# Moving the backward product behind four base chunks, and three stages of a tower kernel onto other engines

## The chip, the cores and the metric

The kernel runs on one core of a Trainium2 chip. The metric is the device time of one execution in microseconds (us); for the kernel before it is the median of 3 runs. The core has a matrix engine (TensorE, PE in the profile; its weight loads are PEld), a vector engine (VectorE, DVE), an activation engine (ScalarE, ACT), a general engine (GpSimd, POOL) and a queue engine (SyncE, SP), and 16 DMA engines that move data between the memory and the core.

## The reference

The reference makes 64 tiles of 128 x 1024 from a state-space kernel, and passes each through two residual blocks:

```python
h = tok(log_dt, Lambda, x, 1024)            # (64, 128, 1024): a sum of 64 decaying waves per row
h = h + attn(layernorm(h))                  # autocorrelation
h = h + ffn(layernorm(h))                   # base matrix plus 8 mixed low-rank experts

# attn, per row of 1024
f = rfft(x); corr = irfft(f * conj(f))
weights, delay = top_k(corr, 6)             # 6 = int(log 1024)
out = sum_k softmax(weights)[k] * x[(i + delay[k]) % 1024]

# ffn, per tile
base = x @ W_org.T                          # 1024 x 1024
coeffs = softmax((mean(x) @ Wq.T) @ lora_keys.T / sqrt(128))
h = x @ lora_down[e]                        # 8 experts of rank 64 = 512 columns
out = base + sum_e coeffs[e] * (h[e] @ lora_up[e])
```

The correlation of a real row is symmetric, so the kernel looks for lag 0 and for the three best lags of one half, and adds the mirrored lags 1024 - k for two of them.

## The kernel before

The program has two parts. The first (up to about 274 us) makes the 64 tiles and stores them in memory as `k_rows`. The second, the function `tower`, is what the change touches. It is a software pipeline over the 64 tiles: a step works on several tiles at once, `off` 4 to -1 (the tile whose statistics are taken is four ahead of the tile whose base product runs). `steps` writes out the first and last steps and puts two steps in a hardware loop. Every engine runs its own list in program order, with semaphores between them (`upto(engine, name, r, u, off)` waits until `name` was counted for that tile); there is no planner, the order is as written.

What one step does, by engine:

- **ScalarE**: squares of the spectrum `sq` (L890), the rounded half `ph` hi of the power (L900), the normalized tile `xn` (L907), the scaled expert activations `hs` (L914) and their rounded half `hh` hi (L919), the rounded half `fh` hi of the folded tile (L925), the copy `osb` of the backward product's second half (L929), then `rows`: a Copy over `kt` that sums each row (L878) and a Square that sums squares (L880), then `x2n` (L947), the exponentials of the correlation weights (L951), the first term of the gathered sum (L958), and the eight copies of the transposed tile `xT` (L968).
- **VectorE**: the output row (L1014), the power `pw` (L1025), three sums of gathered rows (L1002 for slot 2, L1002 for slot 0, L1006 for slot 1, which writes `x2`), `ph` lo (L1037), the even half of the fold (L1040 to L1047), `hh` lo (L1052), the second layernorm's statistics (L985 to L991), the correlation `cb` (L1060, L1061) with its maxima and lags up to `vals_ready` (L1063 to L1083), `fh` lo (L1086), the weights `wfac` (L1092 to L1101), `xT` lo (L1117) and the scores.
- **GpSimd**: the odd half of the fold (L835 to L842), `n2` (L845, L847), `scale1`, which turns the row sums into the first layernorm's mean, variance and scale (L812 to L821), then the five row numbers `idx` = lag + row base (L857), three indirect gathers (L862) and two accumulating ones for the mirrored lags (L867), each of the last two after the plain gather of its slot has landed.
- **TensorE**: forward transform (L1160), the mean (L1191), the down product (L1136), two of the eight base chunks (L1143), the backward transform (L1168), the other six chunks, the transposes of `x2n` (L1174), the low-rank product (L1151).
- **SyncE** issues, in this order in a step: the load of `kt`, the store of the output, the transpose of `ph` into `pT`, the two writes of `k_twice` (from which the gathers read), the transpose of `hh` into `hT`, the transpose of `fh` into `foT`, the load of `kb`. Each waits for its own semaphore, and what stands behind waits with it.

`gb` has one buffer per slot, so the gathers of a tile wait for `x2_ready` of the tile before, and for `vals_ready` of their own.

## Time and profile before

| | |
|---|---|
| median of 3 runs | 2282.54 us |
| lowest and highest | 2275.8 and 2284.3 us |
| the profiled execution | 2288.44 us |
| its span, first to last instruction | 2286.6 us |
| mean granted TensorE clock | 0.931 |
| busy, share of the span | PE 83%, PEld 46%, DVE 67%, ACT 50%, POOL 37% |
| DMA | 461.94 MB, mean 202 GB/s |

The span has 32704 instructions. The busy shares are averages over the first part, the pipeline's filling and the 60-odd steps of it, and these have different limits; the rows below are mostly of one step in the steady part.

### The profile page before, as it was taken

How to read it: one execution, taken by the hardware profiler on the slowest of the kernel's cores; microseconds unless marked ns; L12 is line 12 of the kernel's file. 1: busy time of each engine (PE TensorE's matmuls, PEld its weight loads, DVE VectorE, ACT ScalarE, POOL GpSimd, SP SyncE). 2: the span in 40 equal slices, each digit the busy share in tenths (PEclk: the TensorE clock that was granted, in tenths of full speed). 3: DMA queues.
4: the chain of work that ended last, by engine and by line, in shares of the span. 5: the costliest groups of instructions: out<-in, count | busy, mean ns of one | idle time of the engine just before them, and what ended most of it. 6: DMA issues, size and time to landing. Idle time of an engine off the chain costs nothing.

```text
span 2286.6 us, 32704 instructions
## 1 busy us (share of the span) xinstructions
PE 1888.1 (83%) x9620; PEld 1041.2 (46%) x9620; DVE 1542.7 (67%) x3264; ACT 1133.6 (50%) x3163; POOL 852.3 (37%) x1044
## 2 busy tenths in 40 slices
PE   0477427888888998899888999888898998889889
PEld 0355314444444444444444444444444444444444
DVE  8999555666666666667666666666666666666662
ACT  6799644444444444444444444444444444444432
POOL 3000044344444444444444444344434443444431
PEclk9988758999999999999999999999999999999999
DMA  5377777888878878778888787787887878877873
GB/s 206 104 226 222 225 211 200 207 206 194 205 212 212 205 209 212 198 206 208 208 213 220 202 213 215 207 197 190 213 214 206 211 213 206 208 193 208 209 181 84
DMA packets 388361, 461.94 MB, mean 202 GB/s; under 512 B 280560, under 2 KB 280944, under 8 KB 388208
## 3 DMA queue, kind: packets, MB, share of 16 engines
q1 hardware_dynamic: 342256, 293.86, 46.8%
q0 software_dynamic: 46080, 167.79, 29.6%
q8 instruction: 10, 0.16, 0.0%
q14 instruction: 15, 0.12, 0.0%
HBM read 260.25 MB, written 134.22 MB: 173 GB/s over the span
## 4 chain that ended last, share of the span: by engine, by line
PE 38%; DMA 21%; DVE 11%; DVEq 6%; issue 4%; POOL 3%; ACT 3%; POOLq 0%; SPq 0%; ACTq 0%
PE acc L1143 17%; DMA pT<-ph 11%; PE acc L1151 10%; DMA gb<-k_twice,idx 9%; PE fe L1160 5%; PE fe L1168 5%; DVE part_sum L1002 4%; DVEq L1042 2%; POOL gb L862 2%; ACT sq L890 2%; PE tr L1174 2%; DVE ph L1037 1%; DVEq L1003 1%; POOL idx L857 1%; DVEq L1055 1%
## 5 line engine op out<-in xcount | busy, mean ns | idle before, releaser
L1143 PE MATMUL acc<-w,xT 128*128 128x512 f16 x3072 | 725.4, 395 | 0.0
L1143 PEld LDWEIGHTS acc<-w,xT 128*128 128x128 f16 x3072 | 314.1, 102 | 384.3 <-issue 54.6
L867 POOL DMA_INDIRECT gb<-k_twice,idx x128 | 203.3, 1588 | 380.4 <-DMA gb<-k_twice,idx 365.9
L1151 PE MATMUL acc<-u,hT 128*128 128x512 f16 x1536 | 342.0, 379 | 0.0
L1136 PE MATMUL hps<-d,xT 128*128 128x512 f16 x1536 | 341.8, 379 | 0.0
L1168 PE MATMUL fe<-inv,pT 128*128 128x258 f16 x768 | 140.1, 354 | 217.9 <-DMA pT<-ph 217.9
L1117 DVE TENSOR_TENSOR xT<-tr,xT 128x512 f16<-128x512 f32 x128 | 88.5, 692 | 243.7 <-ACT xT L968 243.7
L890 ACT ACTIVATE sq<-fe 128x1024 f32<-128x1024 f32 x64 | 65.5, 1024 | 345.0 <-PE fe L1160 345.0
L862 POOL DMA_INDIRECT gb<-k_twice,idx x192 | 197.3, 1027 | 92.3 <-POOL idx L857 52.1
L1136 PEld LDWEIGHTS hps<-d,xT 128*128 128x128 f16 x1536 | 150.9, 101 | 166.3
L1151 PEld LDWEIGHTS acc<-u,hT 128*128 128x128 f16 x1536 | 150.3, 98 | 167.0
L1160 PE MATMUL fe<-fwd,foT 128*128 128x256 f16 x1536 | 184.7, 279 | 48.4 <-DMA foT<-fh 48.4
L1168 PEld LDWEIGHTS fe<-inv,pT 128*128 128x128 f16 x768 | 89.1, 121 | 273.0 <-issue 247.2
L1002 DVE SCALAR_TENSOR_TENSOR part_sum<-gb,wfac,part_sum 128x1024 f32<-128x1024 f32 x128 | 171.1, 1336 | 37.0 <-DMA gb<-k_twice,idx 36.9
L583 PE MATMUL ps_k<-wav,wp 128*128 128x256 f32 x512 | 136.6, 433 | 71.5 <-DVE wp L567 71.5
L1160 PEld LDWEIGHTS fe<-fwd,foT 128*128 128x128 f16 x1536 | 153.0, 100 | 83.5 <-issue 50.1
L845 POOL TENSOR_TENSOR n<-c,mhalf 128x1 f32<-128x1 f32 x64 | 36.3, 568 | 401.6 <-DVEq L992 401.6
L914 ACT ACTIVATE hs<-hps,coef 128x64 f32<-128x64 f32 x512 | 112.0, 330 | 134.1 <-PE hps L1136 89.8
L968 ACT ACTIVATE xT<-tr 128x128 f16<-128x128 f32 x512 | 133.2, 291 | 58.4 <-PE tr L1174 58.4
L1014 DVE SCALAR_TENSOR_TENSOR x<-acc,scale,x 128x1024 f32<-128x1024 f32 x64 | 82.1, 1283 | 114.3 <-PE acc L1151 114.3
L583 PEld LDWEIGHTS ps_k<-wav,wp 128*128 128x128 f32 x512 | 111.5, 221 | 96.3 <-ACT kst L523 40.8
L958 ACT ACTIVATE part_sum<-kb,wfac 128x1024 f32<-128x1024 f32 x64 | 79.4, 1241 | 139.4 <-issue 75.1
(191 smaller groups left out, 2821.5 us busy)
## 6 DMA issues: line engine op xcount, KB each, us to landing
k_twice<-kt SPq DMA_DIRECT2D x128, 512.0 KB, 3.9
k_rows<-kst SPq DMA_DIRECT2D x64, 512.0 KB, 6.4
kt<-k_rows SPq DMA_DIRECT2D x64, 512.0 KB, 8.4
kb<-k_rows SPq DMA_DIRECT2D x64, 512.0 KB, 6.5
out<-x SPq DMA_DIRECT2D x64, 512.0 KB, 6.3
gb<-k_twice,idx POOLq DMA_INDIRECT x320, 8.7
wa<-in_w_re SPq DMA_DIRECT2D x16, 256.0 KB, 2.8
wb<-in_w_im SPq DMA_DIRECT2D x16, 256.0 KB, 3.0
```

Of the source, the lines that this page charges most:

```text
L583: last = nc.tensor.matmul(ps[:, j, q * PART:(q + 1) * PART], wp[:, u, j, 2 * q:2 * q + 2].rearrange("p a c -> p (a c)"), wav[:, u, j], sta ...
L862: G.indirect_dma_start(gb[:, s], None, twice[u % 2], bass.IndirectOffsetOnAxis(ap=idx[:, s:s + 1], axis=0)).then_inc(gathered[s], 16)
L867: G.indirect_dma_start(gb[:, s], None, twice[u % 2], bass.IndirectOffsetOnAxis(ap=idx[:, 3 + s:4 + s], axis=0), compute_op=ALU.add).then_i ...
L890: A(sq[:, :, :], fe[:, :, :], ACT.Square, scale=1.0 / 32).then_inc(S["sq_done"], 1)
L914: last = A(hs[:, e * R:(e + 1) * R], hps[:, e * R:(e + 1) * R], ACT.Copy, scale=coef[:, e:e + 1])
L968: last = A(xT[:, t, 0, c], tr[:, b, (c % 4) * P:(c % 4 + 1) * P], ACT.Copy, accum_out=xsum[:, c:c + 1])
L1002: stt(part_sum[:, :], gb[:, s], wf[:, t, s:s + 1], part_sum[:, :], ALU.mult, ALU.add)
L1136: m = mm(hps[:, :], x[:, a, c], d16[:, b, c], start=first, stop=last)
L1143: m = mm(acc[:, o], x[:, a, c], w16[:, b, c, o * 512:(o + 1) * 512], start=c == 0 and (a, b) == (0, 0), stop=False, skip_group_check=True)
L1151: m = mm(acc[:, o], hT[:, a, c], u16[:, b, c, o * 512:(o + 1) * 512], start=False, stop=c == RC - 1 and a == 1, skip_group_check=True)
L1160: m = mm(fe[:, part // 2, (part % 2) * Q:(part % 2 + 1) * Q], foT[:, a, 2 * part + c], fwd[:, b, 2 * part + c], start=c == 0 and (a, b) == ...
L1168: m = mm(fe[:, part, 0:MS], pT[:, a, 2 * part + c], inv[:, b, 2 * part + c], start=c == 0 and (a, b) == (0, 0), stop=c == 1 and a == 1)
```

## The change

- The four constants of `per` go; `eps` and two `rowbase` columns (float, base 1 and base 1023) come, so `const_ready` counts 5.
- GpSimd's three small operations on the first layernorm's row sums go; ScalarE makes the mean with a Copy and the variance plus epsilon with an Identity, both 128 x 1, between and behind the two sweeps. `rows` for tile +4 moves from behind `osb` to ahead of it.
- On GpSimd `scale1` moves ahead of `n2`, and the addition that made `idx` goes: VectorE's two last `tensor_scalar` operations add the row base themselves and write `lag`, which the gathers read.
- On VectorE `ph` lo moves ahead of the sum for slot 2, and `fh` lo from behind `vals_ready` to ahead of `cb`.
- On TensorE the backward transform runs after four base chunks instead of two, and the first of four low-rank chunks before the transposes of `x2n`.

```diff
             def scale1(r, u, off):
                 a = (u + off) % 2
-                upto(pool, "row_sum", r, u, off)
-                G.tensor_tensor(c1[:, a, 1:2], rows1[:, 0:1], per[:, 0:1], ALU.mult).then_inc(S["mean1"], 1)
-                upto(pool, "row_squares", r, u, off)
-                G.tensor_tensor(share[:, :], rows1[:, 1:2], per[:, 1:2], ALU.mult).then_inc(S["share1"], 1)
-                upto(pool, "share1", r, u, off)
-                G.tensor_tensor(c1[:, a, 0:1], share[:, :], per[:, 2:3], ALU.add).then_inc(S["stats1"], 1)
                 upto(pool, "stats1", r, u, off)
...
-                    G.tensor_tensor(idx[:, :], lag[:, :], rowbase[:, :].broadcast_to([P, LAGS]), ALU.add)\
-                        .then_inc(S["idx_ready"], 1)
-                    upto(pool, "idx_ready", r, u, 2)
                     pool.sem_inc(may_gather, 1)
                     for s in range(GATHERS):
                         G.indirect_dma_start(gb[:, s], None, twice[u % 2],
-                                             bass.IndirectOffsetOnAxis(ap=idx[:, s:s + 1], axis=0)).then_inc(gathered[s], 16)
+                                             bass.IndirectOffsetOnAxis(ap=lag[:, s:s + 1], axis=0)).then_inc(gathered[s], 16)
...
                 A(swept[:, :], kt[:, a], ACT.Copy, accum_out=rows1[:, 0:1]).then_inc(S["row_sum"], 1)
+                upto(act, "row_sum", r, u, off)
+                A(c1[:, a, 1:2], rows1[:, 0:1], ACT.Copy, scale=-1.0 / L).then_inc(S["mean1"], 1)
                 upto(act, "mean1", r, u, off)
                 A(swept[:, :], kt[:, a], ACT.Square, bias=c1[:, a, 1:2], accum_out=rows1[:, 1:2])\
                     .then_inc(S["row_squares"], 1)
+                upto(act, "row_squares", r, u, off)
+                A(c1[:, a, 0:1], rows1[:, 1:2], ACT.Identity, scale=1.0 / L, bias=eps[:, :]).then_inc(S["stats1"], 1)
...
+                if has(r, u, 2):
+                    upto(dve, "p_hi", r, u, 2)
+                    V.tensor_tensor(ph[:, 1], pw[:, :], ph[:, 0], ALU.subtract).then_inc(S["p_lo"], 1)
                 if has(r, u, 1):
                     upto(dve, "acc0_done", r, u, 1)
                     gather_sum(r, u, 2)
...
+                if has(r, u, 3):
+                    upto(dve, "fold_hi", r, u, 3)
+                    V.tensor_tensor(fh[:, 1], fo[:, :, :].rearrange("p a b -> p (a b)"), fh[:, 0], ALU.subtract)\
+                        .then_inc(S["fold_lo"], 1)
                 if has(r, u, 2):
 
                     upto(dve, "o_copied", r, u, 2)
...
-                    ts(lag[:, 3:5], pick[:, 0, 0:2], -1.0, float(L - 1), ALU.mult, ALU.add)
-                    dve.drain()
-                    ts(lag[:, 0:3], pick[:, 0, 0:3], 1.0, None, ALU.add)
+                    ts(lag[:, 3:5], pick[:, 0, 0:2], -1.0, rowbase[:, 1:2], ALU.mult, ALU.add)
+                    dve.drain()
+                    ts(lag[:, 0:3], pick[:, 0, 0:3], rowbase[:, 0:1], None, ALU.add)
                     dve.drain().then_inc(S["vals_ready"], 1)
...
                 if has(r, u, 0):
-                    upto(pe, "h_turned", r, u, 0, 16)
-                    for c in range(RC):
-                        if at(r, u, 0):
-                            pe.wait_ge(up_lo, 1)
-                        m = lora_up([c])
-                    m.then_inc(S["acc_done"], 1)
-            BACK_AT = 2
+                    lora_up(range(1, RC)).then_inc(S["acc_done"], 1)
+            BACK_AT = 4
```

The lines of the kernel after are a few lower: L1143 is L1139 there, L1168 is L1164, L1174 is L1170, L1151 is L1147.

TensorE, one whole step just behind the hardware loop, before:

```order
L1160 MATMUL fe<-fwd,foT 128x256 x24
L1191 MATMUL mean<-sc,mean_of 128x8
L1136 MATMUL hps<-d,xT 128x512 x24
L1143 MATMUL acc<-w,xT 128x512 x12
L1168 MATMUL fe<-inv,pT 128x258 x12
L1143 MATMUL acc<-w,xT 128x512 x36
L1174 MATMUL tr<-ident,x2n 128x128 x8
L1151 MATMUL acc<-u,hT 128x512 x24
```

The same step after:

```order
L1156 MATMUL fe<-fwd,foT 128x256 x24
L1187 MATMUL mean<-sc,mean_of 128x8
L1132 MATMUL hps<-d,xT 128x512 x24
L1139 MATMUL acc<-w,xT 128x512 x24
L1164 MATMUL fe<-inv,pT 128x258 x12
L1139 MATMUL acc<-w,xT 128x512 x24
L1147 MATMUL acc<-u,hT 128x512 x6
L1170 MATMUL tr<-ident,x2n 128x128 x8
L1147 MATMUL acc<-u,hT 128x512 x18
```

Twelve matmuls of the base product moved from behind the backward product (the one that reads `pT`) to ahead of it, and six of the low-rank product, which read `hT`, ahead of the transposes.

VectorE, from the sum that writes `x2` to the start of the maxima, before:

```order
L1006 SCALAR_TENSOR_TENSOR x<-gb,wfac,part_sum 128x1024
L985 BN_STATS st<-x 128x6
L986 BN_STATS st<-x 128x6
L988 BN_AGGR mv<-st 128x2
L978 TENSOR_SCALAR c<-mv 128x1 x2
L1060 TENSOR_TENSOR cb<-fe,osb 128x257
L1061 TENSOR_TENSOR cb<-fe,osb 128x256
L1063 MAX best<-cb 128x8
```

And after:

```order
L1002 SCALAR_TENSOR_TENSOR x<-gb,wfac,part_sum 128x1024
L981 BN_STATS st<-x 128x6
L982 BN_STATS st<-x 128x6
L984 BN_AGGR mv<-st 128x2
L974 TENSOR_SCALAR c<-mv 128x1 x2
L1055 TENSOR_TENSOR fh<-fo,fh 128x1024
L1060 TENSOR_TENSOR cb<-fe,osb 128x257
L1061 TENSOR_TENSOR cb<-fe,osb 128x256
L1063 MAX best<-cb 128x8
```

The subtraction that writes `fh` lo now stands between `x2` and the correlation, from which the lags and so the gathers come.

ScalarE, from the rounded half of the fold to `x2n`, before:

```order
L925 ACTIVATE fh<-fo 128x1024
L929 ACTIVATE osb<-fe 128x257
L878 ACTIVATE swept,rows<-kt 128x1024
L880 ACTIVATE swept,rows<-kt,c 128x1024
L947 ACTIVATE x2n<-x,n 128x1024
```

And after:

```order
L921 ACTIVATE fh<-fo 128x1024
L868 ACTIVATE swept,rows<-kt 128x1024
L870 ACTIVATE c<-rows 128x1
L872 ACTIVATE swept,rows<-kt,c 128x1024
L875 ACTIVATE c<-rows,eps 128x1
L927 ACTIVATE osb<-fe 128x257
L943 ACTIVATE x2n<-x,n 128x1024
```

The two sweeps and two small operations now run before the copy of the backward product instead of after it.

## Rows read from the trace of the kernel before

**Rows 1.** The page: busy time and share of the span of each engine.

```profile
PE 1888.1 (83%) x9620; PEld 1041.2 (46%) x9620; DVE 1542.7 (67%) x3264; ACT 1133.6 (50%) x3163; POOL 852.3 (37%) x1044
```

**Rows 2.** Waits of TensorE: us in total, times, longest us.

```profile
PE fe L1168 <- DMA pT<-ph: 217.9, 64, 19.5
```

**Rows 3.** Chain of waits, 684 to 716 us: start us, us, what.

```profile
689.15 0.87 PE tr L1174 x8
690.02 5.18 PE acc L1151 x24
695.20 2.63 PE fe L1160 x24
...
699.75 1.19 DVE part_sum L1002
...
702.17 6.97 DMA pT<-ph
...
709.28 2.24 PE fe L1168 x12
```

**Rows 4.** Timeline, 684 to 717 us: start us, us, engine, what [idle before].

```profile
684.63 1.23 DVE L1086 TENSOR_TENSOR fh<-fo,fh 128x1024 f16<-128x1024 f32 x1
684.71 1.20 POOL L857 TENSOR_TENSOR idx<-lag,rowbase 128x5 uint32<-128x5 uint32 x1
686.74 1.08 POOL L862 DMA_INDIRECT gb<-k_twice,idx  x1 [0.83 <-POOL idx L857]
...
695.18 1.57 POOL L867 DMA_INDIRECT gb<-k_twice,idx  x1 [4.85 <-DMA gb<-k_twice,idx]
...
705.73 1.06 ACT L925 ACTIVATE fh<-fo 128x1024 f16<-128x1024 f32 x1
...
708.17 1.28 DVE L1006 SCALAR_TENSOR_TENSOR x<-gb,wfac,part_sum 128x1024 f32<-128x1024 f32 x1 [0.57 <-DMA gb<-k_twice,idx]
...
710.42 2.22 SPq L772 DMA_TRANSPOSE hT<-hh  x1
...
711.90 1.05 ACT L878 ACTIVATE swept<-kt 128x1024 f16<-128x1024 f32 x1
...
712.03 0.43 DVE L1060 TENSOR_TENSOR cb<-fe,osb 128x257 f32<-128x257 f32 x1 [0.63 <-ACT osb L929]
...
713.34 1.15 ACT L880 ACTIVATE swept<-kt,c 128x1024 f16<-128x1024 f32 x1 [0.30 <-POOL c L812]
...
716.01 1.23 DVE L1086 TENSOR_TENSOR fh<-fo,fh 128x1024 f16<-128x1024 f32 x1
```

**Rows 5.** Tile gb: instructions, durations in ns, and DMA flight times.

```profile
L1006 DVE SCALAR_TENSOR_TENSOR x<-gb,wfac,part_sum x64: 1275/1280/1286, 343.5 to 2248.4; 128x1024 f32<-128x1024 f32 x64
...
DMA to landing us min/median/max: 4.6/8.8/10.9
```

**Rows 6.** Waits of VectorE: us in total, times, longest us.

```profile
DVE cb L1060 <- ACT osb L929: 30.8, 36, 2.3
...
DVE x L1006 <- DMA gb<-k_twice,idx: 5.1, 13, 0.6
```

**Rows 7.** Line L857: duration in ns min/median/max, first and last start.

```profile
L857 POOL TENSOR_TENSOR idx<-lag,rowbase x64: 193/1197/1198, 321.5 to 2230.1; 128x5 uint32<-128x5 uint32 x64
```

**Rows 8.** Stretches of one step: us, busy PE, PEld, DVE, ACT, POOL; PEclk, DMA share, GB/s.

```profile
684.50:686.00 1.50, 1.50 (x9) 0.68 (x8) 1.37 (x3) 0.39 (x2) 1.33 (x2) 1.00 0.00 0
686.00:689.00 3.00, 3.00 (x16) 1.39 (x15) 0.73 (x5) 1.24 (x1) 1.96 (x2) 1.00 0.70 131
...
692.00:695.00 3.00, 3.00 (x15) 1.37 (x14) 1.09 (x3) 0.29 (x3) 0.00 (x0) 1.00 1.01 395
...
710.00:713.00 3.00, 3.00 (x12) 1.51 (x10) 2.11 (x8) 1.39 (x3) 0.76 (x2) 0.50 0.94 345
...
684.50:715.20 30.70, 27.16 (x142) 14.38 (x141) 19.57 (x46) 13.57 (x40) 12.10 (x16) 0.94 0.83 205
```

**Rows 9.** Tile hT: flight times of its transpose.

```profile
DMA to landing us min/median/max: 3.1/4.6/5.3
```

More of the change, by code:

```diff
@@ L639, in tower @@
         rows1 = sb("rows1", [P, 2])
-        share = sb("share", [P, 1])
-        per = sb("per", [P, 3])
+        eps = sb("eps", [P, 1])
         st2 = sb("st2", [P, 12])
@@ L802, in _ @@
             G.memset(mhalf[:, :], -0.5).then_inc(const_ready, 1)
-            G.memset(per[:, 0:1], -1.0 / L).then_inc(const_ready, 1)
-            G.memset(per[:, 1:2], 1.0 / L).then_inc(const_ready, 1)
-            G.memset(per[:, 2:3], LN_EPS).then_inc(const_ready, 1)
-            G.iota(rowbase[:, :], [[0, 1]], base=0, channel_multiplier=ROW).then_inc(const_ready, 1)
-            pool.wait_ge(const_ready, 6)
+            G.memset(eps[:, :], LN_EPS).then_inc(const_ready, 1)
+            G.iota(rowbase[:, 0:1], [[0, 1]], base=1, channel_multiplier=ROW,
+                   allow_small_or_imprecise_dtypes=True).then_inc(const_ready, 1)
+            G.iota(rowbase[:, 1:2], [[0, 1]], base=L - 1, channel_multiplier=ROW,
+                   allow_small_or_imprecise_dtypes=True).then_inc(const_ready, 1)
+            pool.wait_ge(const_ready, 5)
             def scale1(r, u, off):
                 a = (u + off) % 2
-                upto(pool, "row_sum", r, u, off)
-                G.tensor_tensor(c1[:, a, 1:2], rows1[:, 0:1], per[:, 0:1], ALU.mult).then_inc(S["mean1"], 1)
-                upto(pool, "row_squares", r, u, off)
-                G.tensor_tensor(share[:, :], rows1[:, 1:2], per[:, 1:2], ALU.mult).then_inc(S["share1"], 1)
-                upto(pool, "share1", r, u, off)
-                G.tensor_tensor(c1[:, a, 0:1], share[:, :], per[:, 2:3], ALU.add).then_inc(S["stats1"], 1)
                 upto(pool, "stats1", r, u, off)
@@ L842, in step @@
                     G.tensor_tensor(fo[:, 3], lo, hi, ALU.add).then_inc(S["fold_odd"], 1)
+                if has(r, u, 4):
+                    scale1(r, u, 4)
                 if has(r, u, 1):
@@ L847, in step @@
                     G.tensor_tensor(n2[:, 1:2], c2[:, 1:2], n2[:, 0:1], ALU.mult).then_inc(S["norm2"], 1)
-                if has(r, u, 4):
-                    scale1(r, u, 4)
                 if has(r, u, 2):
@@ L925, in step @@
                     A(fh[:, 0], fo[:, :, :].rearrange("p a b -> p (a b)"), ACT.Copy).then_inc(S["fold_hi"], 1)
+                if has(r, u, 4):
+                    rows(r, u, 4)
                 if has(r, u, 2):
@@ L939, in step @@
                     A(u16[:, 0], up_st[:, :, :], ACT.Copy, scale=scale[:, 2:3]).then_inc(up_hi, 1)
-                if has(r, u, 4):
-                    rows(r, u, 4)
                 if has(r, u, 1):
@@ L980, in _ @@
             stt = V.scalar_tensor_tensor
-            dve.wait_ge(const_ready, 6)
+            dve.wait_ge(const_ready, 5)
             def stats(src, st_, mv_, c_, name):
@@ L1034, in step @@
                     ts(coef[:, :], ex8[:, :], soft[:, 3:4]).then_inc(S["coef_ready"], 1)
-                if has(r, u, 2):
-                    upto(dve, "p_hi", r, u, 2)
-                    V.tensor_tensor(ph[:, 1], pw[:, :], ph[:, 0], ALU.subtract).then_inc(S["p_lo"], 1)
                 if has(r, u, 3):
@@ L1079, in step @@
                     V.copy_predicated(pick[:, :, 2], own[:, 1:2].broadcast_to([P, 2]), best[:, :, 1])
-                    ts(lag[:, 3:5], pick[:, 0, 0:2], -1.0, float(L - 1), ALU.mult, ALU.add)
+                    ts(lag[:, 3:5], pick[:, 0, 0:2], -1.0, rowbase[:, 1:2], ALU.mult, ALU.add)
                     dve.drain()
-                    ts(lag[:, 0:3], pick[:, 0, 0:3], 1.0, None, ALU.add)
+                    ts(lag[:, 0:3], pick[:, 0, 0:3], rowbase[:, 0:1], None, ALU.add)
                     dve.drain().then_inc(S["vals_ready"], 1)
-                if has(r, u, 3):
-                    upto(dve, "fold_hi", r, u, 3)
-                    V.tensor_tensor(fh[:, 1], fo[:, :, :].rearrange("p a b -> p (a b)"), fh[:, 0], ALU.subtract)\
-                        .then_inc(S["fold_lo"], 1)
                 if has(r, u, 2):
@@ L1177, in _ @@
             tr_flat = tr[:, :, :].rearrange("p a b -> p (a b)")
-            pe.wait_ge(const_ready, 6)
+            pe.wait_ge(const_ready, 5)
             def step(r, u):
@@ L1204, in step @@
                     base(x, range(BACK_AT, IC)).then_inc(S["base_done"], 1)
+                if has(r, u, 0):
+                    if at(r, u, 0):
+                        pe.wait_ge(up_lo, 1)
+                    upto(pe, "h_turned", r, u, 0, 16)
+                    lora_up(range(0, 1))
                 if has(r, u, 1):
```

8 lines of the change are left out of this document (4 added, 4 removed).

## The prediction

> **What bounds the kernel now.** I read the page first: TensorE is the busiest engine, 83% of the span [rows 1]. Then its waits: nearly all the idle time in the steady part stands before the backward product, for `pT`, 217.9 us over 64 tiles, 3.4 us in each [rows 2]. The chain of waits says how that wait comes about: forward product (695.20 + 2.63 = 697.83), square, power, then the sum for slot 2 (699.75), which has nothing to do with the power, then `ph` lo, the transpose (issued 702.17, 6.97 us), the backward product at 709.28, and from there TensorE without a pause to the next forward product [rows 3]. That is the first loop; it has 3.4 us of idleness in it.
>
> The timeline of the same step shows a second loop [rows 4]. The lags are ready just before `fh` lo starts (684.63). GpSimd adds the row base, the first gather starts at 686.74, the first accumulating one at 695.18 when its slot has landed, and `x2` at 708.17 waited 0.57 us for it. Behind `x2` VectorE does the statistics, then `cb` (712.03), then the lags, and `fh` lo starts again at 716.01. 708.17 - 684.63 = 23.5 us for the gathers, 716.01 - 708.17 = 7.8 us for VectorE, 31.4 us for the step. The mean step is (2248.4 - 343.5) / 63 = 30.24 us, from the first and last `x2` [rows 5]. The second loop is nearly as tight as the first: `x2` waited for a gather in 13 of 64 steps, never over 0.6 us, and `cb` for `osb` 30.8 / 64 = 0.5 us a step [rows 6]. So what the first loop gives back, the second takes after a fraction of a microsecond, unless it gets shorter too.
>
> **The change, part by part.**
>
> *Backward product later.* Twelve matmuls at 5.18 / 24 = 0.216 us are 2.6 us of work that fills the wait. In the step of the rows TensorE is busy 27.16 us, part of it below full clock (mean 0.94) [rows 8]; so this loop alone would allow about 27.3 us. `ph` lo ahead of the sum takes 1.19 us out of the 697.83 to 702.17, so `pT` is issued 3.1 us behind the forward product; with 6.97 us of flight it is there at 10.1, and TensorE reaches the backward product after a down product and four chunks, 48 x 0.216 = 10.4 us. No wait is left there, and no loss in VectorE's new wait for `ph` hi (half the elements of the sweep at 711.90, so some 0.6 us): behind it stands the sum for slot 2, which waits for its gather.
>
> *First low-rank chunk ahead of the transposes.* It needs `hT`, issued 2.25 us after `x2` starts (710.42 - 708.17) and 4.6 us in flight [rows 4, 9]: 6.9 us behind `x2`. From there to the next forward product's end: 5.18 + 0.87 + 2.63 = 8.7 us, so 15.6; from that end to the next `x2` 708.17 - 697.83 = 10.3 us. Together 25.9 us: under 27.3, no bound.
>
> *Row base on VectorE.* The addition took 1.20 us and goes. Bounds: 0.19 us, its shortest time [rows 7], and 2.1 us, all that lies between the lags and the first gather. I take 1.2: the 0.83 us behind it is bracketed as wait for that addition but ends in issuing work that stays. The 1.20 itself is odd for 128 x 5 numbers: it runs beside `fh` lo on VectorE (684.63 to 685.86) and ends with it, and alone it takes 0.19 [rows 4, 7]. The Trainium skill (GPSIMD Engine Reference, Specifications) says GpSimd shares its SBUF interfaces with VectorE and contends with instructions that have two SBUF inputs; the trace agrees. By that rule the move is not free: `fh` lo now stands where GpSimd computes `n2`, up to 1.0 us later. That delays `x2n` only, and the transposes that read it now stand behind the first low-rank chunk, at 6.9 + 1.3 = 8.2 us behind `x2`; the statistics are done at 3.2 (712.03 - 708.17 less the wait of 0.63), two small operations of which one can stretch to 1.2 and a sweep like that at 711.90 make it about 7. It costs nothing.
>
> *`fh` lo ahead of `cb`.* 1.23 us on VectorE inside the gather loop, between `x2` and the lags. Bounds: 0 if `cb` would have waited for `osb` anyway, and 1.23. I take 1.2, since the backward product is no longer late (below). What it buys: `foT` is issued right behind `hT`, and its transfer is over when the gathers begin. Before, it was issued just ahead of them, and the DMA engines go from 0.00 in 684.5 to 686 to 0.70 in 686 to 689, with the first gather issued at 686.74 only, and stand at 1.01 in 692 to 695 [rows 8]: the gathers' time is the time of full DMA engines. Bounds of what they gain: 0, and 3 x 0.70 = 2.1 us. I take 0.7.
>
> *`cb`'s wait for `osb`* (0.5 us a step) goes for the most part, since the backward product ends about 13 us behind the forward one and `x2` starts behind 10.3 or later: 0.4, bounds 0 and 0.5. *VectorE late at `x2`*: in 51 of 64 steps the gather was there first, by little; with `ph` lo and TensorE early VectorE comes in time: 0.2, bounds 0 and 0.6.
>
> *Statistics on ScalarE ahead of `osb`.* Two sweeps of 1.05 and 1.15 us, and between and behind them the read of the sum and a small activation: the gap between them, 713.34 - 712.95 = 0.39 us, holds the read, a GpSimd operation and two hand-offs, and I take 0.45 for each. About 3.1 us from the end of `fh` hi, 706.79, to 709.9 [rows 4]. `osb` is then needed 3.2 + 1.2 = 4.4 us behind `x2`, at 712.6. Cover 2.7 us; cost nothing. Three waits between ScalarE and GpSimd go, off the path.
>
> *Sum.* On the gather loop: -1.2 - 0.7 - 0.4 - 0.2 + 1.2 = -1.3 us a step, 28.9 us in place of 30.24; TensorE then idles some 1.5 us, waiting for `hT`. Over 62 steps 81 us. Filling, first part and last tile stay. The profiled execution has 2288.4 us, 5.9 over the median of the runs, a quarter of a percent; from it 2207, from the median 2202. I say 2200.
>
> Clock: behind the wait for `pT` the granted clock falls, 0.50 in 710 to 713 [rows 8], that is the lower of its levels, 1.2 GHz, after TensorE had stood still. With shorter gaps this goes, but TensorE is off the path then; it is no term.
>
> **Rivals.**
>
> *A: the gathers get much shorter and TensorE is the bound.* For it: most of a gather's 8.8 us is queueing, since the quickest took 4.6 [rows 5]. Against: five gathers and four large copies stay in the same 20 us. If they lose 1.6 us more, the step is TensorE's, 27.3 to 27.5: 2.8 x 62 = 174 us, 2109. The Trainium skill (DMA: Bandwidth & Descriptors, Anatomy of one DMA) gives 2.0 us plus bytes / 436e3 for a DMA issued by GpSimd, an estimate of 3.2 us for 0.5 MB; by that the gather loop would be far from binding before and after, and this rival certain. The trace disagrees: 8.8 us in the median, at a DMA share of 1.
>
> *B: the gathers land no earlier, and `fh` lo is paid.* If the DMA engines' throughput sets the landing whatever starts it, the 1.2 us of `fh` lo less the 0.4 and 0.2 stay: +0.6 x 62 = 37, less a little, 2310 to 2320. It decides where the landing gains less than 0.6 us a step. For: share 1.01. Against: the engines stand idle just ahead of `foT` [rows 8], so its work can move into that hole.
>
> *C: no change that shows.* Landing earlier by about 0.6: 2271 to 2294.
>
> **How the numbers follow.** The forecast case (2146 to 2250, its own range: 0.5 to 2.2 us a step) 0.70; A 0.12; B 0.10; C 0.08. A measurement of this kernel tells 0.5% (11 us) from no change: faster 0.82, same 0.08, slower 0.10. The range leaves out most of B, half of C and most of A: 2135 to 2262.
>
> **What would show it.** In the profile after: the step from the first and last `x2`; under 1 us a step for TensorE's wait for `pT`, and a new one of 1 to 2 us before the first low-rank chunk, for `hT`; `x2` waiting for a gather in most steps; the first gather about 0.9 us behind the lags; `cb` 4.4 us behind `x2`; no wait of `cb` for `osb`. I am wrong if TensorE has no idle time left (A), if the time from the lags to the last gather's landing is still 22 to 23 us (B), or if `osb` comes late because ScalarE is still in its sweeps.

## The result, and the profile after

The kernel after takes 2362.59 us (median of 4 runs, 2347.1 to 2407.83) where the one before takes 2279.94 (4 runs, 2275.8 to 2284.3): a ratio of 1.034, interval 1.0274 to 1.0405. The ratio leaves out the longest run of the kernel after. The change makes the kernel 3.4% slower; 2200 us was predicted, with a range of 2135 to 2262. The profiled execution has 2356.32 us, its span 2354.3, its mean granted TensorE clock 0.917.

The page of the kernel after, busy time by engine, and then the first entries of the chain that ended last, by line:

```profile
PE 1869.1 (79%) x9620; PEld 1031.4 (44%) x9620; DVE 1498.4 (64%) x3264; ACT 1160.2 (49%) x3291; POOL 805.7 (34%) x787
...
DMA pT<-ph 26%; PE acc L1139 14%; PE acc L1147 13%; PE fe L1156 6%; DMA gb<-k_twice,lag 5%; PE fe L1164 5%; ACT sq L886 2%; PE tr L1170 2%; DVE pw L1021 2%; DVE ph L1025 2%; ACT ph L896 1%; PE hps L1132 1%; POOL gb L852 0%; DVE x L1002 0%; DVE fh L1055 0%
```

TensorE has as many matmuls as in [rows 1] and less of the span. The transfer of `pT` alone is 26% of the chain. The waits of the kernel after (us in total, times, longest us) say the same:

```profile
PE fe L1164 <- DMA pT<-ph: 309.0, 60, 18.5
DVE x L1002 <- DMA gb<-k_twice,lag: 183.3, 47, 12.3
DVE part_sum L998 <- DMA gb<-k_twice,lag: 147.5, 75, 4.6
```

The wait for `pT`, which four base chunks were to cover, grew from 217.9 us [rows 2] to 309.0. `x2` waited 5.1 us in all for its gather [rows 6] and now waits 183.3, up to 12.3 at once. A stall of 12 us against a longest of 0.6 before is no queue that grew a little. Flight here is the time from the issue of a DMA to its landing. The flight times of the two tiles, gb first and then pT, and ahead of them gb's first and last `x2`:

```profile
L1002 DVE SCALAR_TENSOR_TENSOR x<-gb,wfac,part_sum x64: 1277/1284/1287, 339.8 to 2318.0; 128x1024 f32<-128x1024 f32 x64
...
DMA to landing us min/median/max: 4.4/9.2/20.8
...
DMA to landing us min/median/max: 3.1/9.2/19.9
```

And those of tile pT in the kernel before:

```profile
DMA to landing us min/median/max: 3.1/5.7/7.0
```

The step is (2318.0 - 339.8) / 63 = 31.40 us, 1.2 more than the 30.24 of [rows 5]. The maxima say most: a gather of up to 20.8 us where the longest was 10.9, a `pT` of up to 19.9 where it was 7.0. Taking the 63 steps one by one, from `x2` to `x2`, splits them into two kinds: 36 short ones with a mean of 28.08 us (none over 29.1) and 27 long ones with a mean of 35.83 us (30.8 to 40.4, all but two over 33). A step over 30.7 us is called long from here on. Before, the 59 middle steps lie between 28.7 and 31.5 us. So the mean is one that no step has: more than half the steps are faster than the forecast step of 28.9, and the others cost 7.8 us more each.

A short step in the kernel after, timeline (start us, us, engine, what, idle before):

```profile
1268.78 1.07 POOL L852 DMA_INDIRECT gb<-k_twice,lag  x1 [4.79 <-DVEq L1083]
...
1275.54 0.36 SPq L751 DMA_DIRECT2D out<-x  x1
...
1278.08 1.55 POOL L857 DMA_INDIRECT gb<-k_twice,lag  x1 [2.11 <-DMA gb<-k_twice,lag]
...
1279.02 1.43 SPq L756 DMA_TRANSPOSE pT<-ph  x1
...
1287.31 1.28 DVE L1002 SCALAR_TENSOR_TENSOR x<-gb,wfac,part_sum 128x1024 f32<-128x1024 f32 x1 [0.52 <-DMA gb<-k_twice,lag]
...
1288.29 1.55 PE L1164 MATMUL fe<-inv,pT 128*128 128x258 f16 x12 [2.16 <-DMA pT<-ph]
```

And the long step just ahead of it:

```profile
1233.44 1.05 POOL L852 DMA_INDIRECT gb<-k_twice,lag  x1 [4.78 <-DVEq L1083]
...
1242.66 1.99 POOL L857 DMA_INDIRECT gb<-k_twice,lag  x1 [2.23 <-DMA gb<-k_twice,lag]
1243.31 2.06 SPq L756 DMA_TRANSPOSE pT<-ph  x1
...
1258.43 2.74 PE L1164 MATMUL fe<-inv,pT 128*128 128x258 f16 x12 [7.95 <-DMA pT<-ph]
1259.34 1.28 DVE L1002 SCALAR_TENSOR_TENSOR x<-gb,wfac,part_sum 128x1024 f32<-128x1024 f32 x1 [5.34 <-DMA gb<-k_twice,lag]
```

The same things are issued in the same order: five gathers, the output store, the transposing DMA of `pT`. In the short step the transpose comes 10.24 us behind the first gather and flies 9.1 us, in the long one 9.87 us behind and 15.0 us. The last gather, issued 0.65 us ahead of the transpose, suffers with it. The chain of waits has it as one link in either step (start us, us, what), the long step first:

```profile
1242.66 16.57 DMA gb<-k_twice,lag
...
1278.08 9.12 DMA gb<-k_twice,lag
```

Before, the same `pT` was issued 702.17 - 686.74 = 15.4 us behind the first gather [rows 3, 4] and flew 3.1 to 7.0 us.

The distance to the first gather hardly differs between the two steps. The distance to the *last* gather does: the transpose is issued 1243.31 - 1242.66 = 0.65 us behind it in the long step, 1279.02 - 1278.08 = 0.94 us in the short one. Taken over all steps this splits them without exception. In the 27 long steps `pT` is issued at most 0.86 us behind the last gather (in five of them ahead of it), and flies 11.9 us or more. In the short steps that have a `pT` it is issued 0.91 us or more behind, and flies at most 9.5 us.

What the DMA engines do in the long step (stretch, us, busy PE, PEld, DVE, ACT, POOL; PEclk, DMA share, GB/s):

```profile
1243.40:1250.00 6.60, 6.60 (x32) 3.02 (x31) 3.92 (x7) 2.39 (x10) 5.27 (x4) 1.00 1.19 216
1250.00:1255.00 5.00, 0.48 (x3) 0.00 (x0) 1.98 (x2) 3.92 (x8) 0.76 (x2) 1.00 1.05 85
1255.00:1259.30 4.30, 0.87 (x5) 0.65 (x6) 0.00 (x0) 0.00 (x0) 0.00 (x0) 0.55 0.18 34
```

For 5 us the share is 1.05, as in the full stretch of [rows 8], but only 85 GB/s move where 395 moved there: the engines hold packets and bring little through. So it is not a queue of more bytes. In the last stretch the mean granted clock is 0.55, near the lower of its two levels (1.2 and 2.4 GHz), after TensorE had stood still: the backward product takes 2.74 us instead of 1.55, a further 1.2 us of the long step.

**Theory.** The transposing DMA (`pT`, `foT`) and GpSimd's indirect gathers slow each other when both are in flight. `ph` lo ahead of the sum brings `pT` from about 15 us behind the first gather to about 10, into the two accumulating gathers. T in the quoted expectations is this theory, in some of them in a narrower form that wants the output store and the first accumulating gather in flight; the rivals are that the output store, beside which `pT` now flies, is its partner; that the accumulation is; that plain crowding of the DMA engines is enough; and that the loss lies in another part of the change.

### The profile page after: what moved, and what is told of

Same layout as the page of the kernel before. It is cut to its first block, busy times and chain, and to the rows that moved or that the text cites. A ratio compares the mean times of both kernels' runs of the same rounds, so it can differ in the third digit from the quotient of the medians.

```text
span 2354.3 us, 32576 instructions
## 1 busy us (share of the span) xinstructions
PE 1869.1 (79%) x9620; PEld 1031.4 (44%) x9620; DVE 1498.4 (64%) x3264; ACT 1160.2 (49%) x3291; POOL 805.7 (34%) x787
## 2 busy tenths in 40 slices
DMA packets 388360, 461.93 MB, mean 196 GB/s; under 512 B 280560, under 2 KB 280944, under 8 KB 388208
## 4 chain that ended last, share of the span: by engine, by line
PE 41%; DMA 32%; DVE 5%; ACT 4%; issue 2%; DVEq 1%; POOL 0%; SPq 0%; ACTq 0%; POOLq 0%
DMA pT<-ph 26%; PE acc L1139 14%; PE acc L1147 13%; PE fe L1156 6%; DMA gb<-k_twice,lag 5%; PE fe L1164 5%; ACT sq L886 2%; PE tr L1170 2%; DVE pw L1021 2%; DVE ph L1025 2%; ACT ph L896 1%; PE hps L1132 1%; POOL gb L852 0%; DVE x L1002 0%; DVE fh L1055 0%
## 5 line engine op out<-in xcount | busy, mean ns | idle before, releaser
L1139 PE MATMUL acc<-w,xT 128*128 128x512 f16 x3072 | 716.8, 392 | 0.0
L1139 PEld LDWEIGHTS acc<-w,xT 128*128 128x128 f16 x3072 | 310.5, 101 | 377.3 <-issue 43.0
L1164 PE MATMUL fe<-inv,pT 128*128 128x258 f16 x768 | 132.8, 341 | 309.2 <-DMA pT<-ph 309.0
L1147 PE MATMUL acc<-u,hT 128*128 128x512 f16 x1536 | 352.4, 379 | 0.3 <-DMA hT<-hh 0.2
L852 POOL DMA_INDIRECT gb<-k_twice,lag x192 | 190.0, 989 | 344.4 <-DVEq L1083 296.6
L857 POOL DMA_INDIRECT gb<-k_twice,lag x128 | 213.8, 1671 | 273.2 <-DMA gb<-k_twice,lag 259.1
L998 DVE SCALAR_TENSOR_TENSOR part_sum<-gb,wfac,part_sum 128x1024 f32<-128x1024 f32 x128 | 181.7, 1420 | 147.7 <-DMA gb<-k_twice,lag 147.5
L1164 PEld LDWEIGHTS fe<-inv,pT 128*128 128x128 f16 x768 | 86.5, 118 | 361.9 <-issue 338.0
L1147 PEld LDWEIGHTS acc<-u,hT 128*128 128x128 f16 x1536 | 149.8, 98 | 168.3 <-DMA hT<-hh 2.7
L1002 DVE SCALAR_TENSOR_TENSOR x<-gb,wfac,part_sum 128x1024 f32<-128x1024 f32 x64 | 82.1, 1284 | 183.5 <-DMA gb<-k_twice,lag 183.3
L927 ACT ACTIVATE osb<-fe 128x257 f32<-128x257 f32 x64 | 24.7, 385 | 236.6 <-PE fe L1164 236.0
L943 ACT ACTIVATE x2n<-x,n 128x1024 f32<-128x1024 f32 x64 | 79.4, 1241 | 124.7 <-POOL n L842 124.7
```

The lines of the kernel that those rows point to most:

```text
L852: G.indirect_dma_start(gb[:, s], None, twice[u % 2], bass.IndirectOffsetOnAxis(ap=lag[:, s:s + 1], axis=0)).then_inc(gathered[s], 16)
L857: G.indirect_dma_start(gb[:, s], None, twice[u % 2], bass.IndirectOffsetOnAxis(ap=lag[:, 3 + s:4 + s], axis=0), compute_op=ALU.add).then_i ...
L998: stt(part_sum[:, :], gb[:, s], wf[:, t, s:s + 1], part_sum[:, :], ALU.mult, ALU.add)
L1139: m = mm(acc[:, o], x[:, a, c], w16[:, b, c, o * 512:(o + 1) * 512], start=c == 0 and (a, b) == (0, 0), stop=False, skip_group_check=True)
L1147: m = mm(acc[:, o], hT[:, a, c], u16[:, b, c, o * 512:(o + 1) * 512], start=False, stop=c == RC - 1 and a == 1, skip_group_check=True)
L1164: m = mm(fe[:, part, 0:MS], pT[:, a, 2 * part + c], inv[:, b, 2 * part + c], start=c == 0 and (a, b) == (0, 0), stop=c == 1 and a == 1)
```

## The experiments

Times are medians; where there is a ratio, the kernel was timed in rounds beside the one before on the same chip. Steps are taken as above.

### `ph` lo back behind the sum for slot 2

```diff
-                if has(r, u, 2):
-                    upto(dve, "p_hi", r, u, 2)
-                    V.tensor_tensor(ph[:, 1], pw[:, :], ph[:, 0], ALU.subtract).then_inc(S["p_lo"], 1)
                 if has(r, u, 1):
                     upto(dve, "acc0_done", r, u, 1)
                     gather_sum(r, u, 2)
...
+                if has(r, u, 2):
+                    upto(dve, "p_hi", r, u, 2)
+                    V.tensor_tensor(ph[:, 1], pw[:, :], ph[:, 0], ALU.subtract).then_inc(S["p_lo"], 1)
```

> The kernel after with one part undone: the subtraction that writes ph lo stands behind the sum for slot 2 and the coefficients again. Theory T (the transpose of the power collides): in the kernel after the step lasts 27 to 29 us in 35 of 63 steps and 31 to 40 us in the others, and of the 28 long ones 27 have the pT transpose issued less than 10.5 us behind the first gather, while the output store and the first accumulating gather are still in flight. The old place makes the transpose wait for the third gather's landing (9.6 us) and then some 2.5 us, so it is issued at about 12; the long steps go, the step is about 28.3 us, the time 2180 to 2205 us. Rival D (density: the shorter step leaves the DMA engines no slack, whatever the order): long steps stay at about the same share, 2330 to 2370 us.

Measured: 2176.15 us, ratio 0.9519 (0.9493 to 0.9545), a little under the expected 2180 to 2205. The mean step is 28.54 us and none is long. `pT` is issued 15.5 us behind the first gather, as before the change and later than the 12 us that was expected, and at least 3.1 us behind the last. Waits, and flight times of tile pT:

```profile
PE fe L1164 <- DMA pT<-ph: 150.3, 59, 18.6
...
DMA to landing us min/median/max: 3.1/4.1/6.4
```

One subtraction of 0.7 us, put one place later, takes 186 us off the kernel. The rest of the change is worth having: 4.8% under the kernel before.

### Everything as in the kernel after, but the transpose held until the output store has landed

```diff
+                    if has(r, u, -1):
+                        sp.wait_ge(out_stored[tm], store_need)
...
                     sp.dma_start(pT[:, :, :, :].rearrange("p a c h -> p (a c) h"),
```

> The kernel after, with ph lo early as it is, but the issue of the pT transpose also waits until the output store issued just ahead of it has landed (one more wait on SyncE). In the short steps the store lands 15.5 to 16.5 us behind the first gather and pT lands at 19.5 anyway. Theory T: the transpose no longer runs beside the store and the first accumulating gather; no long steps, 28.3 to 29 us a step, 2185 to 2230 us. Rival D: long steps stay. Rival P (what makes the long steps is only that TensorE gets pT at a bad moment, the transfers themselves are harmless): the step gets longer by the hold, all steps near 30 or more.

Measured: 2158.81 us, ratio 0.9438 (0.9413 to 0.9462), under the expected 2185 to 2230. The mean step is 28.29 us and only the first of the 63 is long (31.4); that one has no store to wait for, its transpose is issued 1.5 us ahead of the last gather and flies 12.9 us. The timeline of a later step, and the flight times of tile pT:

```profile
1228.06 1.07 POOL L855 DMA_INDIRECT gb<-k_twice,lag  x1 [4.79 <-DVEq L1086]
...
1234.81 0.36 SPq L752 DMA_DIRECT2D out<-x  x1
1239.58 1.54 POOL L860 DMA_INDIRECT gb<-k_twice,lag  x1 [4.76 <-issue]
1244.61 1.24 SPq L759 DMA_TRANSPOSE pT<-ph  x1
1248.09 1.28 DVE L1005 SCALAR_TENSOR_TENSOR x<-gb,wfac,part_sum 128x1024 f32<-128x1024 f32 x1
1248.60 1.49 PE L1167 MATMUL fe<-inv,pT 128*128 128x258 f16 x12 [3.14 <-DMA pT<-ph]
...
DMA to landing us min/median/max: 3.1/3.5/12.9
```

The transpose starts 5 to 6 us later than in the kernel after and lands earlier: 1248.6, which is 20.5 us behind the first gather, against 24.9 in the long step shown above. With a wait *added* on the path, the kernel is 204 us faster than the kernel after. All other parts of the change stand here as there, so none of them makes the long steps without the early transpose. The store is not yet excluded as the partner.

### `pT` by a plain copy of the same bytes

```diff
-                    sp.dma_start(pT[:, :, :, :].rearrange("p a c h -> p (a c) h"),
-                                 ph[:, :, :].rearrange("p a f -> p (a f)"), transpose=True).then_inc(S["p_turned"], 16)
+                    sp.dma_start(pT[:, :, :, :].rearrange("p a c h -> p (a c h)"),
+                                 ph[:, :, :].rearrange("p a f -> p (a f)")).then_inc(S["p_turned"], 16)
```

> The kernel after, with pT filled by a plain copy of the same 0.25 MB from ph in place of the transposing transfer; the power is then not transposed, so the correlation, the lags and all behind them are those of another array. Issue time and order are those of the kernel after. Theory T in its narrow form (it is the transposing of 2-byte elements in 4096 pieces of 256 bytes that collides): no long steps, about 28 us each, 2180 to 2210 us. Rival Q (any transfer on SyncE's queue behind the store collides with the gathers): long steps stay, 2300 us or more.

Measured, one run: 2173.45 us (2180 to 2210 was expected), mean step 28.50, none long, with the copy issued where the kernel after issues its transpose (9.8 us behind the first gather). Its issues: size, and median us to landing:

```profile
pT<-ph SPq DMA_DIRECT2D x64, 256.0 KB, 8.8
```

A copy of 256 KB at that place takes 8.8 us, the price of a crowded stretch, and never more than 10.3, also where it is issued less than 0.9 us behind the last gather. Crowding alone makes no long step; the transpose does. The copy differs from it in two ways, though: it does not transpose, and it is not cut small. The kernel after moves 280560 packets of under 512 bytes, this one 214000, some 1000 fewer for each `pT` (so the 4096 pieces of the expectation are too many). No run copies the bytes in small pieces without transposing them.

### The last two gathers without accumulation

```diff
-                                             bass.IndirectOffsetOnAxis(ap=lag[:, 3 + s:4 + s], axis=0),
-                                             compute_op=ALU.add).then_inc(mirrored[s], 16)
+                                             bass.IndirectOffsetOnAxis(ap=lag[:, 3 + s:4 + s], axis=0)).then_inc(mirrored[s], 16)
```

> The kernel after, with the last two gathers plain in place of accumulating: they overwrite the first two, so the mirrored lags replace two of the direct ones in the sum. Same order, sizes and semaphores. Theory T with the accumulation as the partner of the transpose: the read of the destination goes, long steps go, 2180 to 2210 us. If the partner is any gather in flight (the queue that GpSimd fills), long steps stay, at 31 to 40 us in a third to a half of the steps.

Measured, one run: 2210.15 us. 16 of 63 steps are long, with a mean of 32.29 us and at most 33.55; 22 flights of `pT` are over 10 us, the longest 14.5. So the accumulation is not what it takes, but with it the long steps are more (27) and longer (35.83). The split by the last gather shows here too: all 22 of these flights have `pT` issued less than 0.6 us behind it or ahead of it, and the 30 that are issued 0.8 us or more behind fly at most 7.3 us.

### `ph` lo ahead of the sum as the only change to the kernel before

The kernel before with the lines of the first diff moved the other way.

> The kernel before with one part of the change alone: ph lo ahead of the sum for slot 2. Theory T says the collision needs the transpose to start while the output store and the first accumulating gather are in flight. In the kernel before, pT is issued 15 us behind the first gather; this part moves it 1.2 to 1.5 us ahead, to 13.5, still behind the store's landing (13 to 16): few or no long steps, and the step 0.5 to 1 us shorter because TensorE's wait for pT shrinks, 2225 to 2290 us. Rival S (this part does the harm whatever stands around it): long steps in a third or more, 2320 us or more.

Measured: 2306.31 us against 2278.22, ratio 1.0132 (1.0106 to 1.0159). This is slower than the expectation allowed (2225 to 2290), and faster than its rival did (2320 or more), so both missed. `pT` is issued 13.2 us behind the first gather on average, not 15.4, and 7 flights exceed 10 us, up to 14.0:

```profile
DVE x L1006 <- DMA gb<-k_twice,idx: 48.1, 29, 7.0
```

`x2`'s longest wait for a gather is 7.0 us, where it was 0.6 [rows 6]. So this part brings long flights by itself, whatever stands around it. Again all 7 have `pT` issued 0 to 0.82 us behind the last gather. They say nothing against the store as the partner, since it was still in flight in each of them. TensorE gains nothing from the earlier issue: the median flight of `pT` is 7.4 us where it was 5.7, and the wait for it 233.1 us in all where it was 217.9 [rows 2].

### The output store issued behind `pT`'s landing

```diff
-                if has(r, u, -1):
-                    sp.wait_ge(S["out_ready"], out_need)
-                    sp.dma_start(out_rows[bass.ds(rowm, H), :], x2[:, tm]).then_inc(out_stored[tm], 16)
...
+                if has(r, u, -1):
+                    if has(r, u, 2):
+                        sp.wait_ge(S["p_turned"], turned_need)
+                    sp.wait_ge(S["out_ready"], out_need)
+                    sp.dma_start(out_rows[bass.ds(rowm, H), :], x2[:, tm]).then_inc(out_stored[tm], 16)
```

> The kernel after, with the store of the output issued only after pT has landed, so that the early transpose runs beside the gathers and the tail of the kt load, and beside no store. If the transpose's partner in the collision is the gathers: pT's flight is over 12 us in a third or more of the steps, as in the kernel after. If the partner is the store: pT's flight is under 9.5 us in all of them, and the steps are alike at 28.5 to 31 us (the late store holds up x2 a little).

Measured, one run: 2510.72 us. No store is in flight beside the transpose, and yet 41 flights of `pT` are over 10 us, 24 of them over 12. Waits, and flight times of tile pT:

```profile
DVE x L1005 <- DMA out<-x: 330.7, 60, 10.8
PE fe L1167 <- DMA pT<-ph: 301.0, 58, 18.6
...
DMA to landing us min/median/max: 3.1/11.5/17.4
```

So the store is not needed. What is left beside the transpose are the gathers and the last 2 to 4 us of the load of `kt`; that the gathers are the partner is read from the split by the last one, which holds here as well: the 41 have `pT` issued at most 0.47 us behind it or ahead of it, and the 13 transposes issued 0.7 us or more behind it fly at most 8.0 us. (The time itself says less: the late store now holds up `x2`, 330.7 us, which is a price of this experiment and not of the change.)

### The other transpose: `fh` lo back behind the lags, with `pT` held

```diff
-                if has(r, u, 3):
-                    upto(dve, "fold_hi", r, u, 3)
-                    V.tensor_tensor(fh[:, 1], fo[:, :, :].rearrange("p a b -> p (a b)"), fh[:, 0], ALU.subtract)\
-                        .then_inc(S["fold_lo"], 1)
```

The same lines stand behind the two operations that write `lag`; the wait of the second experiment stays.

> The kernel with the held transpose (2159 us, 28.3 us a step), with fh lo behind the lags again. It sizes one term of my sum: fh lo ahead of cb costs 1.2 us on the way from x2 to the lags and buys 0.7 us or so in the gathers' time, since foT no longer stands in their way. By the prediction's terms the step is 0.5 us shorter here, 2125 to 2150 us. Rival F (the transposes foT and the gathers collide as pT does when fh lo is late, or the gathers' time grows by all of foT's transfer): 0.5 to 2 us longer a step, 2190 to 2280 us.

Measured: 2495.82 us, ratio 1.094 (1.091 to 1.097), mean step 33.87. The expectation by my terms, 2125 to 2150, fell; the rival that `foT` now meets the gathers was right, and larger than it said. Waits, and flight times of tile foT:

```profile
PE fe L1159 <- DMA foT<-fh: 408.0, 64, 33.8
...
DMA to landing us min/median/max: 6.8/10.1/11.2
```

### The same, with `foT` by a plain copy

```diff
-                    sp.dma_start(foT[:, :, :, :].rearrange("p a c h -> p (a c) h"),
-                                 fh[:, :, :].rearrange("p a f -> p (a f)"), transpose=True).then_inc(S["fold_turned"], 16)
+                    sp.dma_start(foT[:, :, :, :].rearrange("p a c h -> p (a c h)"),
+                                 fh[:, :, :].rearrange("p a f -> p (a f)")).then_inc(S["fold_turned"], 16)
```

> The kernel with the held pT and fh lo behind the lags (2496 us, 34.1 us a step, foT 10 us in flight beside the gathers), with foT filled by a plain copy of the same 0.5 MB from fh in place of the transposing transfer; the forward product then works on an untransposed array, and all behind it is of that. Theory T (transposing transfers and gathers in flight slow each other, whichever transpose it is): foT's flight falls to 3 to 6 us, the step to 28 to 30 us, 2150 to 2250 us. Rival W (foT comes late in the step merely because it is issued late): flight and step hardly change, over 2400 us.

Measured, one run: 2087.51 us, mean step 27.18. The issues of `foT`:

```profile
foT<-fh SPq DMA_DIRECT2D x64, 512.0 KB, 3.7
```

This is faster than the 2150 to 2250 that was expected. The same bytes at the same place fly 3.7 us as a copy and 10.1 as a transpose. The difference of the two kernels, 2495.82 - 2087.51 = 408 us, is 6.5 us a step for one flag.

### Row base on VectorE as the only change to the kernel before

```diff
-                    G.tensor_tensor(idx[:, :], lag[:, :], rowbase[:, :].broadcast_to([P, LAGS]), ALU.add)\
-                        .then_inc(S["idx_ready"], 1)
-                    upto(pool, "idx_ready", r, u, 2)
...
-                    ts(lag[:, 3:5], pick[:, 0, 0:2], -1.0, float(L - 1), ALU.mult, ALU.add)
+                    ts(lag[:, 3:5], pick[:, 0, 0:2], -1.0, rowbase[:, 1:2], ALU.mult, ALU.add)
...
-                    ts(lag[:, 0:3], pick[:, 0, 0:3], 1.0, None, ALU.add)
+                    ts(lag[:, 0:3], pick[:, 0, 0:3], rowbase[:, 0:1], None, ALU.add)
```

> The kernel before with one part alone: the row base written by VectorE, the addition on GpSimd left out. By the terms of my sum this takes 1.2 us a step off the gather loop; the first loop (through pT) still holds the step at about 30, so 2255 to 2280 us. Theory T: foT is issued about 1.4 us behind the lags and its 4096 small pieces now run beside the first gathers, which start 1.2 us earlier; foT's flight goes from 6 to about 10 us as with the held pT and fh lo late, and the forward product waits for it: slower, 2350 to 2500 us.

Measured: 2499.85 us against 2278.43, ratio 1.0974 (1.0945 to 1.1003): as large a loss as that of the late `fh` lo, from an edit that removes one small operation from the path. It is at the upper end of the theory's 2350 to 2500 us. Its timeline, and the flight times of tile foT:

```profile
1226.19 1.22 DVE L1085 TENSOR_TENSOR fh<-fo,fh 128x1024 f16<-128x1024 f32 x1
1227.01 1.35 POOL L861 DMA_INDIRECT gb<-k_twice,lag  x1 [1.19 <-DVEq L1082]
1227.51 1.32 SPq L777 DMA_TRANSPOSE foT<-fh  x1
...
1237.01 5.30 PE L1159 MATMUL fe<-fwd,foT 128*128 128x256 f16 x24 [4.91 <-DMA foT<-fh]
...
DMA to landing us min/median/max: 4.3/10.1/11.2
```

And the transpose in the kernel before, in the step of [rows 4]:

```profile
685.95 1.93 SPq L778 DMA_TRANSPOSE foT<-fh  x1
```

Before, `foT` is issued 0.8 us *ahead* of the first gather (686.74), and flies 4.3 to 6.8 us. Here the gather is 1.3 us earlier by the clock of the step and stands 0.5 us ahead of the transpose, which then flies 10.1 us in the median, and TensorE waits for it 383.8 us in all. The addition on GpSimd, slow because it ran beside `fh` lo, had kept the gather behind the transpose.

### What the other parts are worth

The row base back on GpSimd, with `pT` held:

```diff
+                    G.tensor_tensor(idx[:, :], lag[:, :], ibase[:, :].broadcast_to([P, LAGS]), ALU.add)\
+                        .then_inc(S["idx_ready"], 1)
+                    upto(pool, "idx_ready", r, u, 2)
```

> The kernel with the held transpose (2159 us, 28.3 us a step), with the row base added on GpSimd again (one 128 x 5 addition between the lags and the first gather). It sizes that term of the sum: by the prediction 1.2 us a step, 2225 to 2240 us. But fh lo now stands elsewhere, and alone the addition took 0.19 us, with about 0.8 us of hand-off behind it: by that reading 0.4 to 1.0 us a step, 2185 to 2225 us.

Measured: 2155.95 us, ratio 0.9468 (0.9438 to 0.9498), mean step 28.16. It is as fast as with the base on VectorE (0.9438). From `x2` to the first gather's issue it is 9.59 us instead of 9.44, and the addition, with `fh` lo out of its way, takes (line, ns min/median/max):

```profile
L857 POOL TENSOR_TENSOR idx<-lag,ibase x64: 192/193/197, 317.6 to 2097.6; 128x5 uint32<-128x5 uint32 x64
```

TensorE's order as before (backward product behind two chunks, low-rank product in one piece), with `pT` held:

```diff
-                    upto(pe, "h_turned", r, u, 0, 16)
-                    lora_up(range(0, 1))
...
-            BACK_AT = 4
+            BACK_AT = 2
```

> The kernel with the held transpose, with TensorE's order as before (two base chunks ahead of the backward product, transposes of x2n ahead of the whole low-rank product). By the prediction's terms TensorE's part alone frees 2.6 us of waiting; without it TensorE's loop is forward product, 11.5 us until the held pT, then 19.6 us of products: 31 us a step and the longest loop, 2290 to 2340 us. Rival G (the gather loop bounds the step anyway, TensorE's order is worth nothing): 2155 to 2170 us.

Measured: 2261.84 us, ratio 0.9919 (0.9896 to 0.9942), mean step 29.90, below the 2290 to 2340 that was expected. The two kernels ran on different chips, so the ratios and the steps are compared: 0.9919 against 0.9438, 29.90 us a step against 28.29. TensorE's part is worth 1.6 us a step, about 100 of the 129 us by which the held kernel is ahead of the one before (2288.09 on its chip).

## Why the prediction was wrong

*The step that failed* is in "Backward product later": "`pT` is issued 3.1 us behind the forward product; with 6.97 us of flight it is there at 10.1 ... No wait is left there, and no loss". The issue time was nearly right: 3.4 us behind the forward product, which puts it 10 us behind the first gather instead of 15. The flight was carried over from a row in which the transpose had another neighbourhood: 6.97 us with the gathers nearly over. Among them it is 9.2 us in the median and up to 19.9, and the last gather is stretched with it. The text of rival B shows the assumption behind it, that the DMA engines do a fixed amount of work at a fixed rate whatever its order. The stretch with a share of 1.05 and 85 GB/s shows that they don't.

The size: 25 of the 59 middle steps are long, 35.90 us against 28.15. That is 25 x 7.75 = 194 us. Without it the profiled 2356 would be 2162, close to what the held kernel takes (2158.81). So without this step's failure the forecast of 2200 would have been 2% too slow, within its range.

*The gather loop, in the short steps.* Here the sum can be compared term by term. From `x2` to the first gather's issue: 9.82 us before, 9.44 after, -0.38; the terms (-1.2, -0.4, +1.2) gave -0.4. From there to the last landing: 20.02 before, 18.48 after, -1.54; the term for `foT` gave -0.7, and its upper bound was 2.1. The remainder, in which VectorE is late at `x2`, went from 0.46 to 0.23; 0.2 was given. So the short step is 28.15 and not 28.9, because the `foT` term was half its size. The first gather shows why: it flies 4.7 us on average with `foT` out of its way, and 7.7 before. That term was not the hole of idle engines being filled, as the prediction had it, but the same mutual slowing in a mild form: with `foT` filled by a plain copy beside the gathers, it is 18.56 us from the first gather to the last landing, as short as with `foT` out of the way.

*The row base.* -1.2 and +1.2 for `fh` lo are right in sum, but the two terms are not independent. From `x2` to the first gather, the row base on VectorE alone takes 9.82 us down to 8.27, 1.55 us less; with `fh` lo moved already, which takes 1.0 us off the addition, the same edit is worth only the 0.15 us between 9.59 and 9.44. The Trainium skill (GPSIMD Engine Reference, Specifications) says that GpSimd contends with VectorE instructions that have two SBUF inputs. The trace agrees: the addition takes 1.20 us beside `fh` lo [rows 7] and 0.193 us out of its way. The prediction named this and left the overlap of the two terms out.

*ScalarE, `cb`, the clock.* `cb` waits for `osb` 2.3 us in the whole run, where it was 30.8 [rows 6], and the statistics cost nothing, as predicted. A wait of 1 to 2 us for `hT` before the first low-rank chunk was forecast; it is 0.2 us in the whole run, since TensorE's slack stayed before `pT` (2.2 us in the short step shown).

*The rivals.* B, slower at 2310 to 2320, had the sign but not the mechanism: where the transposes were kept away from the gathers these did land earlier, by 1.4 us (18.6 us behind the first in the held kernel, 20.0 before). A and C did not come. What was missing is a rival that asked what flies beside the moved transfer. Both facts for it stood in the trace, though the second could be plain crowding as well: `hT`, which hardly ever meets a gather, flies 4.6 us [rows 9], and `pT`, of the same 0.25 MB, flew 6.97 [rows 3]; it was issued at 702.17 when the last gather, which `x2` waited for until 708.17, was still in flight.

The Trainium skill (DMA: Bandwidth & Descriptors, Rules for kernel authors) says that a transpose next to ordinary DMAs needs nothing; it says so where it speaks of streams that corrupt each other. For time the runs draw a narrower line: next to the two writes of `k_twice`, ordinary copies, `hT` flies 4.7 us and needs nothing; next to GpSimd's gathers a transpose costs up to 6.5 us a step.

**Left open.** What in the DMA engines the two kinds of transfer contend for, and whether it takes the transposing or only the small packets. Why 0.9 us behind the last gather is the border: on its far side both are in flight too, and `pT` flies 6.5 to 9.5 us, hardly more than the copy at that place (8.8), while the last gather lands 18.4 us behind the first, as in the held kernel. So being in flight together is not enough; the order of the two issues belongs to it. No run moved the transpose by a microsecond to test this border. `foT` shows an order too, but another: 0.8 us ahead of the first gather it flies 6.0 us in the median, 0.5 us behind it 10.1. In the two runs with plain copies other lags are found, so the gathers read other rows; where `pT` is the copy their median flight is 9.2 us, as in the kernel after, and where `foT` is 8.3. Whether gathers issued by another path would do the same was not tried.

## What to carry to other kernels

When a DMA is moved, its flight time doesn't move with it: list what is in flight at the new place, kind by kind, and price the transfer by a row in which it had that company. Keep transposing DMAs out of the stretch in which GpSimd's gathers are in flight, if need be by a wait ahead of the transpose: here it turned a ratio of 1.034 into 0.944. And where an edit makes one queue earlier, look what stood just ahead of it: an order that holds by 0.8 us is not visible in the code. Where steps come in two kinds, sort them by the distance between each pair of issues before looking for a cause: here the distance to the first gather told little, and that to the last one split the steps cleanly.

## What the runs showed of the hardware

- A transpose of 0.25 MB (`pT`) flies 3.5 us in the median with the gathers nearly over, and up to 19.9 beside gathers; one of 0.5 MB (`foT`) 4.6 in the held kernel and 10.1 where it is issued 0.5 us behind the first gather. A gather of 0.5 MB beside a transpose flew 16.57 us; the median of all gathers is 9.2. Plain copies of the same tiles at the same places stayed at 8.8 and 3.7 in the median.
- In the four kernels with an early `pT` (the kernel after, those without accumulation, with `ph` lo alone and with the late store), every flight of it over 10 us, 97 of them, began at most 0.86 us behind the issue of the last gather or ahead of it; none that began 0.91 us or more behind took over 9.5.
- A DMA share at or over 1 is no proof of throughput: 395 GB/s in one such stretch and 85 in another.
- In the kernel after the effect comes or stays away from step to step: 26.4 to 29.1 us or 30.8 to 40.4, with only two steps between 29.1 and 33.
